# Expert rows: from a scatter by rank to plain stores in slot order and a gather by token

**Trace summary.** One profiled execution on the slowest core, in us unless ns is written; L12 is line 12 of the kernel. 1 busy time (PEld: TensorE's weight loads), 2 busy tenths in 40 slices (PEclk: granted clock), 3 DMA queues, 4 the chain that ended last, 5 costly groups with the idle time before them and its releaser, 6 DMA issues.

```text
span 1113.2 us, 21040 instructions
## 1 busy us (share of the span) xinstructions
PE 874.6 (79%) x6928; PEld 570.3 (51%) x6929; DVE 774.8 (70%) x1551; ACT 456.9 (41%) x1007; POOL 683.9 (61%) x891
## 2 busy tenths in 40 slices
PE   4489576879889857887788788886877988888895
PEld 2267443457655434554455445554444765665553
DVE  5779559746557677777777777884787655555587
ACT  3354252123323245665656656673312332333231
POOL 3596677777771278787888886551003777777600
PEclk8689769789999856767766766775987999999998
DMA  6021142123333100001010000002001333333284
GB/s 242 25 82 40 39 141 68 53 76 105 101 101 117 51 21 14 21 14 27 27 40 24 18 1 2 1 1 77 6 1 51 109 102 107 102 107 104 99 245 133
DMA packets 50674, 75.04 MB, mean 67 GB/s; under 512 B 11079, under 2 KB 39947, under 8 KB 50591
## 3 DMA queue, kind: packets, MB, share of 16 engines
q0 software_dynamic: 13216, 37.52, 10.8%
q1 hardware_dynamic: 37375, 36.44, 10.7%
HBM read 51.45 MB, written 22.49 MB: 66 GB/s over the span
## 4 chain that ended last, share of the span: by engine, by line
POOL 27%; DVE 19%; PE 16%; issue 16%; ACT 7%; DVEq 7%; POOLq 5%; DMA 3%; SPq 0%; ACTq 0%
PE PS L256 10%; POOL rank_table L644 8%; POOL sb_xnf L637 8%; DVE sb_xnT L1285 5%; DVE sb_x_sb L831 2%; DVE sb_wkh L1290 2%; POOL sb_region L1394 2%; DVEq L830 2%; POOL sb_wk L1561 2%; ACT sb_wk L1249 2%; DVEq L1296 1%; ACT sb_wkh L1249 1%; PE PS L1185 1%; DVE sb_bst L241 1%; DVEq L239 1%
## 5 line engine op out<-in xcount | busy, mean ns | idle before, releaser
L256 PE MATMUL PS<-sb_region,sb_wkh 88*128 (+1 forms) x1440 | 209.6, 296 | 12.9 <-issue 10.1
L637 POOL DMA_INDIRECT sb_xnf<-token_table,sb_ids x120 | 117.3, 977 | 125.1 <-DVE sb_ids L558 83.8
L256 PEld LDWEIGHTS PS<-sb_region,sb_wkh 88*128 88x128 f16 (+1 forms) x1440 | 137.1, 98 | 66.0 <-issue 24.7
L1285 DVE TENSOR_REDUCE sb_xnT<-PS 128x2 f32<-128x1024 f32 x128 | 155.5, 1216 | 2.4 <-PE PS L1174 2.4
L644 POOL DMA_INDIRECT rank_table<-sb_wa,sb_dest x120 | 118.9, 991 | 38.2 <-issue 34.1
L256 PE MATMUL PS<-sb_xnT,sb_sgu 128*128 128x512 f16 x528 | 133.2, 408 | 1.1 <-DVE sb_lg L430 0.6
L1249 ACT ACTIVATE sb_wk<-PS,sb_xnT 128x512 f32<-128x512 f32 x128 | 86.9, 687 | 70.5 <-DVE sb_xnT L1285 69.7
L889 DVE COPY sb_wa<-PS 128x512 f32<-128x512 f32 x60 | 41.5, 691 | 93.9 <-DMA rank_table<-sb_wa,sb_dest 89.6
L1561 POOL TENSOR_SCALAR sb_wk<-sb_wk 128x512 f32<-128x512 f32 x128 | 79.6, 622 | 37.2 <-ACT sb_wk L1249 29.6
L766 ACT ACTIVATE sb_wk<-PS 128x512 f32<-128x512 f32 (+1 forms) x48 | 28.6, 596 | 169.9 <-PE PS L256 169.9
L684 PE MATMUL PS<-sb_sdn,sb_wkh 128*128 128x256 f16 (+1 forms) x576 | 74.3, 281 | 29.4 <-DVE sb_wkh L849 18.6
(11 more groups left out here) (277 smaller groups left out, 1886.6 us busy)
## 6 DMA issues: line engine op xcount, KB each, us to landing
sb_xnf<-rank_table SPq DMA_DIRECT2D x16, 512.0 KB, 4.5
sb_stg<-gu POOLq DMA_DIRECT2D x13, 352.0 KB, 3.4
token_table<-sb_xnf SPq DMA_DIRECT2D x16, 256.0 KB, 2.3
sb_xnf<-rank_table SPq DMA_DIRECT2D x16, 256.0 KB, 2.8
sb_stg<-gu SPq DMA_DIRECT2D x11, 352.0 KB, 3.0
sb_stg<-dn SPq DMA_DIRECT2D x21, 176.0 KB
sb_stg<-sgu SPq DMA_DIRECT2D x8, 352.0 KB, 6.7
sb_x_sb<-x SPq DMA_DIRECT2D x1, 2048.0 KB, 11.9
```

The source lines that it names most:

```text
L256: last = nc.tensor.matmul(out_, lhs(i, c), rhs(j, c), start=(c == 0 and n == 0 and not begun), stop=(c == C - 1 and n == 2 and not more))
L637: nc.gpsimd.indirect_dma_start(xg[l][:, 2 * (g % XR) + n, :], None, xw[l][:, :], bass.IndirectOffsetOnAxis(ap=ids[:, 2 * g + n:2 * g + n + ...
L1285: nc.vector.tensor_reduce(h_nb[u], PS[:, 2 * u:2 * u + 2, :], AX, ALU.max, negate=True).then_inc(h_max, 1)
```

**Timings so far.**

| what | value |
|---|---|
| time, median of 3 runs | 1113.07 us (1112.32 to 1114.12) |
| the profiled execution | 1114.95 us, span 1113.2 us |
| granted TensorE clock, mean of the span | 0.828 |
| busy share: PE, DVE, ACT, POOL | 79%, 70%, 41%, 61% |
| chain that ended last, by engine | POOL 27%, DVE 19%, PE 16%, issue 16%, ACT 7% |
| 120 gathers of the experts (L637), busy on POOL | 117.3 us |
| 120 scatters (L644), busy on POOL | 118.9 us |

**Reference program.**

```python
x = hidden_states.reshape(-1, 256)
shared = (silu(x @ sw_gate) * (x @ sw_up)) @ sw_down
probs = softmax(x @ router_w.T)
top_w, top_i = top_k(probs, TOP_K)        # layer 0 normalises top_w
w_dense = scatter of top_w to [tokens, experts]
for e in experts:
    h = silu(x @ gate[e]) * (x @ up[e])
    routed += w_dense[:, e] * (h @ down[e])
out = routed + sigmoid(x @ shared_gate_w) * shared
```

**Modification.** Group outputs are stored as they stand, one plain DMA per group on the SP queue, into `slot_table`. The slot of each choice of each token, which routing computes anyway, is kept as `place`, and behind the expert loop GpSimd gathers for each token tile its 2 or 4 rows, one indirect DMA per choice. The scatter, `dest` and the arithmetic for it are gone. One block of the shared expert (6 steps) instead of two stays ahead of the experts, and three instead of two follow. In the routing, VectorE does the routing's piece of a step ahead of the shared product, no longer behind it. Of the weight items, 4 are split ahead of layer 0's gathers, 6 between its gathers (a third of an item after each), 5 behind its experts; SP issues all their loads. The pieces of the next attention that layer 0 interleaves with its shared rest move one or two steps later.

```diff
-    ys = [nc.dram_tensor(f"rank_table_{l}", [TOPK[l] * (T + P) + NS[l] * P, D], F32, kind="Internal").ap() for l in range(2)]
+    ys = [nc.dram_tensor(f"slot_table_{l}", [NS[l] * P, D], F32, kind="Internal").ap() for l in range(2)]
...
+        place = sb("place", [P, 4, NT], U32)
...
+        STATS_STEPS = (4, 8, 14)
...
-        HALF = BLK // 2 * KSH
+        HALF = KSH
...
+            nc.vector.tensor_copy(place[:, 0:k_, :], s_).then_inc(r_place[l].sem, 1)
...
-            nc.vector.scalar_tensor_tensor(idf32[:, 0:n], spare[:, 0:n], float(P), idf32[:, 0:n], ALU.mult, ALU.add)
-            for k in range(1, k_):
-                nc.vector.tensor_scalar(idk[:, k - 1, 0:n], found[:, k], 0.0, float(k * (T + P)), ALU.not_equal, ALU.mult)
-            for k in range(1, k_):
-                dve.drain()
-                nc.vector.tensor_tensor(idf32[:, 0:n], idf32[:, 0:n], idk[:, k - 1, 0:n], ALU.add)
-            dve.drain()
-            nc.vector.tensor_copy(dest[:, 0:n], idf32[:, 0:n]).then_inc(r_ids[l].sem, 1)
...
-        def combine_dma(sp, l):
-            for u in range(2):
-                at_least(sp, e_st[l][u], 0, 32 * (NG[l] // 2))
-
-            def load(t):
-                r = t % CR
-                rows = t * P + (P if t >= NT // 2 else 0)
-                at_least(sp, c_used[l], 0, t + 1 - CR)
-                sp.dma_start(yr[l][r], ys[l][0:TOPK[l] * (T + P), :].rearrange("(k r) d -> r k d", k=TOPK[l])[rows:rows + P]).then_inc(c_ld[l][r].sem, 16)
-            for t in range(CR):
-                load(t)
+        def rows_dma(sp, l):
+            for g in range(NG[l]):
+                at_least(sp, e_y[l], 0, g + 1)
+                sp.dma_start(ys[l][2 * g * P:(2 * g + 2) * P, :].rearrange("(n p) d -> p n d", p=P),
+                             yb[g % 2].rearrange("p (n d) -> p n d", n=2)).then_inc(e_st[l][g % 2].sem, 16)
+                if l == 0 and g % 3 == 1 and g // 3 < LOOP_ITEMS:
+                    load_item(sp, FIRST_ITEMS + 4 + g // 3)
+
+        def out_dma(sp):
             for t in range(NT):
-                if t + CR < NT:
-                    load(t + CR)
-                if l == 1:
-                    at_least(sp, c_used[l], 0, t + 1)
-                    at_least(sp, s_accr[l], 0, t // 4 + 1)
-                    sp.dma_start(out.rearrange("(t p) d -> t p d", p=P)[t], x_sb[:, t, :]).then_inc(out_done, 16)
+                at_least(sp, c_used[1], 0, t + 1)
+                at_least(sp, s_accr[1], 0, t // 4 + 1)
+                sp.dma_start(out.rearrange("(t p) d -> t p d", p=P)[t], x_sb[:, t, :]).then_inc(out_done, 16)
...
-            def scatter(g):
-                at_least(pl, e_y[l], 0, g + 1)
-                for n in range(2):
-                    nc.gpsimd.indirect_dma_start(ys[l][:, :],
-                                                 bass.IndirectOffsetOnAxis(ap=dest[:, 2 * g + n:2 * g + n + 1], axis=0),
-                                                 yb[g % 2][:, n * D:(n + 1) * D], None).then_inc(e_st[l][g % 2].sem, 16)
-
             if l == 0:
-                for n in range(3):
-                    load_item(pl, n)
-                split_items(pl, 0, GU_EARLY)
+                split_items(pl, 0, FIRST_ITEMS)
             at_least(pl, r_ids[l], 0, 1)
             at_least(pl, stored[l], 0, 16 * (NT // 2))
             at_least(pl, wstored[l], 0, 32)
             pl.wait_ge(zeroed[l], 16)
-            for g in range(NG[l] + 6):
-                if g < NG[l]:
-                    gather(g)
-                if g == 6:
-                    at_least(pl, r_ids[l], 0, 2)
-                if g >= 6:
-                    scatter(g - 6)
-
+            for g in range(NG[l]):
+                gather(g)
+                if l == 0 and g // 3 < LOOP_ITEMS:
+                    split_part(pl, FIRST_ITEMS + g // 3, g % 3)
+
+        def stored_rows(pl, l):
+            at_least(pl, r_place[l], 0, 1)
+            for u in range(2):
+                at_least(pl, e_st[l][u], 0, 16 * len(range(u, NG[l], 2)))
+
+        def gather_rows(pl, l, t):
+            r = t % CR
+            at_least(pl, c_used[l], 0, t + 1 - CR)
+            for k in range(TOPK[l]):
+                nc.gpsimd.indirect_dma_start(yr[l][r][:, k, :], None, ys[l][:, :],
+                                             bass.IndirectOffsetOnAxis(ap=place[:, k, t:t + 1], axis=0))\
+                    .then_inc(c_ld[l][r].sem, 16)
...
-                if s >= KSH + 2 and (s - 2) % KSH == 0:
-                    shared_out((s - 2) // KSH - 1)
+                if s == LIST_STEP[l] - 1:
+                    shared_out(0)
+                route_part_dve(dve, l, s)
                 if s < HALF:
                     shared_product(s)
                 if 1 <= s < HALF + 1:
                     shared_low(s - 1)
-                route_part_dve(dve, l, s)
 
...
-                    at_least(dve, e_st[l][u], base * 16, 32 * ((s - 2) // 2))
+                    at_least(dve, e_st[l][u], base * 8, 16 * ((s - 2) // 2))
...
-                for t in range(NT * max(i - 1, 0) // HALF, min(NT * i // HALF, NT - LATE if l == 0 else NT)):
-                    combine(t)
-                    if l == 0 and t % 4 == 3 and t < NT - 4:
-                        stats(*range(t - 3, t + 1))
-                        if t + 1 == EARLY:
-                            stats_end(0, EARLY)
+                if l == 0 and 1 <= i < 1 + NT - LATE:
+                    combine(i - 1)
+                if l == 1 and 2 <= i < 2 + NT:
+                    combine(i - 2)
+                if l == 0 and i in STATS_STEPS:
+                    b = STATS_STEPS.index(i)
+                    stats(*range(4 * b, 4 * b + 4))
+                    if b == 0:
+                        stats_end(0, EARLY)
...
+        FIRST_ITEMS, LOOP_ITEMS = 4, 6
+        LATER_ITEMS = FIRST_ITEMS + LOOP_ITEMS
...
-                if n < GU_EARLY:
-                    load_item(pl, n + 3)
...
+            for n in range(4):
+                load_item(sp, n)
             table_dma(sp, 0)
-            combine_dma(sp, 0)
-            for n in range(EARLY_LOADS, len(items)):
+            for n in range(4, FIRST_ITEMS + 4):
+                load_item(sp, n)
+            rows_dma(sp, 0)
+            for n in range(LATER_ITEMS + 4, len(items)):
                 load_item(sp, n)
             table_dma(sp, 1)
-            combine_dma(sp, 1)
+            rows_dma(sp, 1)
+            out_dma(sp)
...
+        def ahead_pool(pl, inverse_deviation):
+            stored_rows(pl, 0)
+            for t in range(0, 4):
+                gather_rows(pl, 0, t)
+            split_items(pl, LATER_ITEMS, LATER_ITEMS + 1)
+            for t in range(4, 6):
+                gather_rows(pl, 0, t)
+            inverse_deviation(2, 0, EARLY)
             pl.wait_ge(nm_ready, 2)
             queries(pl, 0)
+            for t in range(6, 8):
+                gather_rows(pl, 0, t)
             queries(pl, 1)
+            for t in range(8, 10):
+                gather_rows(pl, 0, t)
             query_integers(pl, 0)
+            for t in range(10, 12):
+                gather_rows(pl, 0, t)
             query_integers(pl, 1)
             queries(pl, 2)
+            for t in range(12, NT):
+                gather_rows(pl, 0, t)
+            split_items(pl, LATER_ITEMS + 1, BEFORE_KEYS)
...
-            inverse_deviation(2, 0, EARLY)
-            queries_pool(pl)
-            split_items(pl, GU_EARLY, BEFORE_KEYS)
+            ahead_pool(pl, inverse_deviation)
             attn1_pool(pl, inverse_deviation)
             inverse_deviation(4)
             ffn_pool(pl, 1)
+            stored_rows(pl, 1)
+            for t in range(NT):
+                gather_rows(pl, 1, t)
 
         @block.scalar
         def _(act):
```

More of the change, by code:

```diff
@@ L143, in gated_flamingo @@
         ids = sb("ids", [P, max(NS)], U32)
-        dest = sb("dest", [P, max(NS)], U32)
-        idf32, spare = (w0_as_f32[:, 2400 + n * max(NS):2400 + (n + 1) * max(NS)] for n in range(2))
-        idk = slotv[:, :, :].rearrange("p t e -> p (t e)")[:, 0:3 * max(NS)].rearrange("p (k j) -> p k j", k=3)
+        place = sb("place", [P, 4, NT], U32)
+        idf32 = w0_as_f32[:, 2400:2400 + max(NS)]
         bst2 = sb("bst2", [P, 2, 2, 16])
@@ L295, in gated_flamingo @@
         r_list = both("r_list", 1)
-        r_ids = both("r_ids", 2)
+        r_ids = both("r_ids", 1)
+        r_place = both("r_place", 1)
         r_tiles = both("r_tiles", 1)
@@ L320, in gated_flamingo @@
         e_ld = list(zip(*(both(f"e_ld{u}", 32 * len(range(u, NG[0], XR))) for u in range(XR))))
-        e_st = list(zip(*(both(f"e_st{u}", 32 * len(range(u, NG[0], 2))) for u in range(2))))
-        c_ld = list(zip(*(both(f"c_ld{r}", 16 * len(range(r, NT, CR))) for r in range(CR))))
+        e_st = list(zip(*(both(f"e_st{u}", 16 * len(range(u, NG[0], 2))) for u in range(2))))
+        c_ld = list(zip(*(both(f"c_ld{r}", 16 * TOPK[0] * len(range(r, NT, CR))) for r in range(CR))))
         c_used = both("c_used", NT)
```

(54 more changed lines are left out.)

**Predicted.** The prediction took GpSimd's gathers and scatters to pace both expert loops. Loops -30, routing stretches -39 and the stretches behind the experts +50 made about 19 us less: 1094 us, range 1077 to 1114 us.

**After the run.** Change in run time: -1.9%.

The changed kernel takes 1091.52 us (median of 8, 1090.17 to 1094.45) against 1112.70 us of the kernel before in the same runs: ratio 0.9808, 95% interval 0.9792 to 0.9824. Its profiled execution took 1092.66 us, with a span of 1090.9 us.

The account below looks back on a forecast made before the run.

Parts of the forecast that it names:

- The loops, "about 30 us": Both expert loops: without scatters TensorE sets the pace, 4.5 us a group instead of about 5; sixty groups give about 30 us.
- 4.2 us of work: Expert loops: TensorE's work per group once the scatters are gone, near 4.2 us.
- few tenths of waits: Expert loops: waits of a few tenths of a microsecond added to TensorE's work, giving 4.5 us a group.
- Even layer 0's splits fit beside that.: Layer 0's expert loop: with plain stores GpSimd needs 2.5 us a group, leaving room for its weight splits.
- Layer 0's routing, 26 us less: Ahead of layer 0's experts: gathers no longer wait behind splits, and VectorE loses six shared steps of about 1.4 us; 26 us less.
- Layer 1's routing, 13 us less: Layer 1's routing stretch: VectorE loses six shared steps of about 1.4 us with the waits around them; 13 us less.
- Layer 0's shared rest, 20 us more: Behind layer 0's experts: six more shared steps, at least 24 us without overlap, but gaps there; 20 us more.
- The last stretch, 30 us more: Behind layer 1's experts: 64 gathers in a row, 80 us, plus some 12 us around them; about 92 against 62 us.
- The forecast of the slower case: Loops bound by TensorE's dependencies gain only 10 us, layer 0's tail grows 35 us: about 1129 us; slower given 0.13.

**Why the prediction came true, and which of its terms were off.**

The forecast was 1094 us with 1077 to 1114 us as the range, 19 us less; measured were 1091.5 us, 21 us less. The main cause was named rightly: from the tenth turn on (a turn is the time from one group's transposes to the next one's) the expert loops ran at the pace of GpSimd's indirect DMAs, and taking the scatters from it frees them. Shown: the kernel before with the plain stores as its only change (it leaves out the gather by token) took 1063.4 us, 51 us less, and layer 1's loop 165.0 us instead of 201.5 us; two idle narrow gathers a group put back on GpSimd brought the loop of the changed kernel to 208.3 us. The rest of the change, which brings the rows back into the tokens' order and moves shared steps and splits, costs some 29 us of span, and this too was foreseen in kind. Term by term:

- **The loops, "about 30 us" for 60 groups at 4.5 us a group instead of 5.** Measured -36.05 us in layer 1 and +0.46 us in layer 0. Two things were off. The pace was put too slow: freed from GpSimd, one group follows another by 3.98 us, as TensorE's gate-and-up products show (242.33, 246.31, 250.29 us in the kernel with the stores alone), and TensorE is then busy in 50.00 of 50 us. The 4.2 us of work, read from 42.02 us in 50, was too high, since in the kernel before a matmul record took 0.136 us of busy time and in the changed kernel 0.124 us; the "few tenths of waits" that I added were GpSimd's too. And the count was too high: in the kernel before, the first nine turns of each loop already took no longer than 3.98 us each on average, and only the 30 behind them in layer 1 (5.16 us each) and the 10 in layer 0 (5.14 us each) were at GpSimd's pace. Forty turns shortened by nearly 1.2 us are some 47 us; the stores alone gave the two loops 46.4 us. The Trainium skill, "Perfetto Trace Analysis", DMA Optimizations, says that balancing DMAs over the engines that can issue them may help where the issuing engine is the bottleneck and not the transfer; this trace agrees, with 1.26 us from issue to issue on GpSimd and 0.36 us for a store on the SP queue.
- **"Even layer 0's splits fit beside that."** This step failed. I summed busy times, 2.5 us of gathers and the splits' own work. GpSimd's queue took 12.8 us for three groups, 4.28 us each, because the drain ahead of each item's last third idled 2.2 to 3.8 us (15.4 us in six items). With the same splits put ahead of the gathers the loop took 86.7 us instead of 98.6 us (95.4 and 95.7 us in two more profiles of the same loop). The start suffered most: the seventh gather came 14.7 us after the first, and TensorE stood waiting for rows. Its granted clock over the loop's first 19 us, a mean of stretches at full clock and at 0.50, was 0.68, against 0.84 before. The fifth group's transposes came 20.3 us after the first ones, with the splits ahead of the gathers 12.8 us:

```profile
202.62 1.08 PE L695 MATMUL PS<-sb_idf,sb_xnf 128*128 128x128 f32 x4 [6.81 <-DMA sb_xnf<-token_table,sb_ids]
222.93 0.60 PE L695 MATMUL PS<-sb_idf,sb_xnf 128*128 128x128 f32 x4
...
211.55 1.09 PE L695 MATMUL PS<-sb_idf,sb_xnf 128*128 128x128 f32 x4 [6.71 <-DMA sb_xnf<-token_table,sb_ids]
224.39 0.60 PE L695 MATMUL PS<-sb_idf,sb_xnf 128*128 128x128 f32 x4
```

The first two lines are of the changed kernel, the last two of the one with the splits ahead. So of the 11.9 us between the two loops 7.5 us fall to the start, and the other 4.4 us to the turns behind it (65.6 against 61.2 us to the last group's transposes).

- **Layer 0's routing, 26 us less, because GpSimd no longer holds the gathers and VectorE loses six shared steps.** Measured 31.0 us. The first reason held: the gathers started 13.8 us after the list, now 0.5 us. The second was right in size only. The list came 17.8 us earlier, but the six steps did not hold it: with 12 steps ahead of the experts again it was written at 198.01 us, 0.3 us later than with 6, while the first expert transposes came 14.1 us later, because TensorE still had the shared steps to do. So taking six steps away keeps TensorE from being the next to hold the experts. The list itself came earlier in part because VectorE works faster while GpSimd stands idle, which I had not counted: with the splits ahead of the gathers it was written 9.0 us later. (The one-hot rows of layer 0 took 13.7 us before, 7.3 us in the changed kernel and 15.8 us with the splits ahead.) The rest, some 9 us, was not separated; VectorE's new order in the routing and the arithmetic for `dest` that is gone are what the change offers for them.
- **Layer 1's routing, 13 us less.** Measured 10.8 us; with 12 steps ahead again it took 9.9 us more, so there the six steps account for nearly all of it.
- **Layer 0's shared rest, 20 us more.** Measured 18.1 us.
- **The last stretch, 30 us more: 64 gathers of 1.25 us in a row and 12 us around them.** Right in kind, measured 38.6 us. The row of gathers took 83.4 us, 1.30 us each, and 16 us lie around it: 3.4 us to the first, and 12.7 us from the last one's end over its landing, the combine, the last shared step, its output and the store. That the gathers and not the 18 shared steps hold the stretch is shown twice: six shared steps fewer shortened it by 4.6 us, half the gathers by 21.1 us.

So the sum was close because errors offset each other, and that is luck. At half a microsecond a group the loops were to give 10 us in layer 0 and 20 us in layer 1; the 10 us that layer 0's loop did not give and 9 us more at the end stand against 16 us more from layer 1's loop, 5 us more from layer 0's routing and 2 us each less of gain and loss elsewhere. The forecast of the slower case, loops bound by TensorE's own dependencies with only 10 us to gain, held for neither layer: layer 1's loop is bound by TensorE busy without a gap and gained 36 us, and layer 0's gain was lost to GpSimd's queue.

What stays open: how the 7.5 us at the start of layer 0's loop divide between waiting for rows and the lower clock, what the other 9 us of the list belong to, and why one profile of the same layer 1 loop is 5.6 us longer.

**What to carry to other kernels.**

A loop with one engine's issues back to back is paced by the count of its issues, and moving half of them to an idle queue gives the time back down to the next engine's work; read that floor from turns in which the pacing engine is not yet in the way (here the first nine, on rows gathered ahead of the scatters, most of them 3.98 us), not from the busy time of the slow turns with today's waits added. Count only the turns that are at the slow pace. The indirection that leaves the loop comes back where its rows are read: ask what runs beside it there, and put work of other engines there that would otherwise be exposed. Filling an engine's gaps with other work has to be counted by its queue, with drains and with what it slows on a neighbour, not by busy time.

**What the runs showed of the hardware.**

- An indirect gather's time on GpSimd did not depend on its width: 945 ns on average for 128 rows of 64 columns, 0.95 us for 128 rows of 272 columns, with 0.3 us between two. A scatter of 128 rows of 256 columns took 0.99 us.
- A drain on GpSimd behind indirect DMAs idled 2.2 to 3.8 us in layer 0's loop; in the kernel with the splits ahead, where a plain load of GpSimd's own stood before the item, it idled 1.0 to 1.2 us (3.0 us the first time), and with tensor work alone 0.15 us.
- VectorE's float16 one-hot rows took 8.30 and 7.47 us for 16 beside GpSimd's splits and 3.66 us without. The Trainium skill, "SBUF — State Buffer", Who interferes with whom, says that some modes of VectorE, which an operation of this kind can enter, use a port pair that it shares with GpSimd, and that whichever comes second waits for the whole instruction. By that rule the trace agrees: the loss, 8.5 us in all, appears only while GpSimd works, and the longest of these instructions, 1.61 us, began and ended with one of GpSimd's subtractions (1.55 us, at 185.4 us). Shortest, median and longest in ns, first with the splits ahead, then in the changed kernel:

```profile
L544 DVE TENSOR_SCALAR sb_xnf<-sb_io,sb_slotk,sb_slotm x96: 297/302/1609, 182.2 to 817.2; 128x128 f16<-128x128 f16 x96
...
L544 DVE TENSOR_SCALAR sb_xnf<-sb_io,sb_slotk,sb_slotm x96: 301/305/314, 181.6 to 815.5; 128x128 f16<-128x128 f16 x96
```
